# The projection's bias added by GpSimd in an earlier stage, setup tables by copies, corner loads moved

**Trace summary.** The page is one execution under the profiler, slowest core; times in us unless marked ns, Lnnn a source line. Parts: engine busy times, 40 slices in busy tenths (PEclk is TensorE's granted clock), DMA queues, the critical chain, the costliest instruction groups (busy, mean ns, idle before and its releaser), DMA issues. The chain is left out here.

```text
span 6161.1 us, 121405 instructions
## 1 busy us (share of the span) xinstructions
PE 5858.3 (95%) x37810; PEld 3443.7 (56%) x37810; DVE 4348.2 (71%) x8484; ACT 3276.4 (53%) x6740; POOL 4318.2 (70%) x1447
## 2 busy tenths in 40 slices
PE   2999999799999999999999999999999999986999
PEld 1777777455555555555555555555555555533566
DVE  1667666677777777777777777777777877736540
ACT  1554555166666666666666666666666666641222
POOL 0333333388888888888888888888888888864453
PEclk9999999699999999999999999999999999996999
DMA  2232322311011001101100110110111000024432
GB/s 47 85 101 98 100 98 95 101 35 35 17 36 33 27 25 37 36 17 36 33 27 25 37 35 17 36 33 27 25 36 35 16 17 17 15 65 126 119 89 45
DMA packets 199805, 297.69 MB, mean 48 GB/s; under 512 B 40436, under 2 KB 164614, under 8 KB 196230
## 3 DMA queue, kind: packets, MB, share of 16 engines
q1 hardware_dynamic: 184206, 269.32, 15.4%
q0 software_dynamic: 12432, 19.38, 1.6%
q10 hardware_dynamic: 2664, 2.62, 0.2%
HBM read 166.35 MB, written 124.51 MB: 47 GB/s over the span
## 5 line engine op out<-in xcount | busy, mean ns | idle before, releaser
L1283 DVE TENSOR_REDUCE tops<-ps_m 128x1 f32<-128x448 f32 (+1 forms) x5600 | 3120.2, 617 | 903.3 <-PE ps_m L1186 854.0
L1259 ACT ACTIVATE prob<-ps_s 128x448 f32<-128x448 f32 (+1 forms) x5600 | 2613.2, 548 | 1746.2 <-PE ps_s L1122 1713.5
L1092 POOL TENSOR_TENSOR tile_sum<-prob 128x1792 f32<-128x1792 f32 x448 | 1802.9, 4024 | 655.2 <-ACT prob L1259 655.0
L1122 PE MATMUL ps_s<-queries,keys 97*128 97x448 f32 (+1 forms) x5600 | 2197.5, 397 | 12.7 <-ACT prob L1259 7.4
L1186 PE MATMUL ps_m<-keys,queries 96*128 96x448 f32 (+1 forms) x5600 | 2090.6, 380 | 36.3 <-DMA keys<-k_parts 21.0
L1092 POOL TENSOR_TENSOR tile_sum<-tile_sum,prob 128x1792 f32<-128x1792 f32 x448 | 1807.2, 4034 | 31.8
L1122 PEld LDWEIGHTS ps_s<-queries,keys 97*128 97x128 f32 (+1 forms) x5600 | 1042.4, 187 | 1152.1 <-ACT prob L1259 659.9
L1138 PE MATMUL ps_o<-prob,values 128*32 128x448 f32 x11200 | 1341.9, 551 | 3.0 <-ACT prob L1259 1.2
L1186 PEld LDWEIGHTS ps_m<-keys,queries 96*128 96x128 f32 (+1 forms) x5600 | 1062.0, 190 | 240.7 <-DVE tops L1283 85.8
L1138 PEld LDWEIGHTS ps_o<-prob,values 128*32 128x32 f32 x11200 | 226.6, 108 | 379.0 <-issue 244.8
L1150 PE MATMUL ps_d<-tile_sum,ones 128*32 128x448 f32 x3584 | 420.2, 541 | 3.2 <-POOL tile_sum L1092 3.2
(11 more groups left out here) (182 smaller groups left out, 4118.6 us busy)
## 6 DMA issues: line engine op xcount, KB each, us to landing
queries<-q_parts SPq DMA_DIRECT2D x288, 160.0 KB, 3.3
keys<-k_parts SPq DMA_DIRECT2D x96, 392.0 KB, 6.9
xT<-in_x SPq DMA_DIRECT2D x56, 224.0 KB, 3.2
hidden<-h SPq DMA_DIRECT2D x28, 448.0 KB, 3.3
q_parts<-hi SPq DMA_DIRECT2D x56, 224.0 KB, 1.9
q_parts<-lo SPq DMA_DIRECT2D x56, 224.0 KB, 1.9
k_parts<-hi SPq DMA_DIRECT2D x56, 224.0 KB, 1.9
k_parts<-lo SPq DMA_DIRECT2D x56, 224.0 KB, 1.9
```

What stands on the lines that cost most here:

```text
L1092: nc.gpsimd.tensor_tensor(tile_sum[k % 2][:, :, :], left, prob[:, t % SLOTS, :, :], ALU.add).then_inc(summed, 1)
L1122: mm = nc.tensor.matmul(o[:, 0:CH], keys[x.u][:, j, at:at + k], queries[x.v][:, j, own:own + CH], start=True, stop=not last, skip_group_ch ...
L1259: nc.scalar.activation(prob[0:k, t % SLOTS, j, :], ps_s[0:k, score_bank(x.hm, i), 0:CH], ACT.Exp).then_inc(exp_done, 1)
L1283: nc.vector.tensor_reduce(tops[0:rows, j, r - blocks[0], c:c + 1], ps_m[0:rows, e % MB, 0:CH], AX.X, ALU.max).then_inc(m_used, 1)
```

**Starting point.**

| what | value |
|---|---|
| time, median of 3 runs | 6173.44 us |
| profiled execution, its own time | 6163.06 us |
| its span in the profile | 6161.1 us |
| granted TensorE clock, mean | 0.979 |
| TensorE (PE) busy | 5858.3 us, 95% |
| VectorE (DVE) busy | 4348.2 us, 71% |
| ScalarE (ACT) busy | 3276.4 us, 53% |
| GpSimd (POOL) busy | 4318.2 us, 70% |

**Task.**

```python
# tokenizer: windows of 4 x 4, shifted, 8 heads
qkv = xt @ w1.T + b1
wei = einsum('bhijpe,bhijqe->bhijpq', Q, K) / scale
wei = wei + pos_emb[rel[..., 0], rel[..., 1]]
wei = wei.at[:, :, -1, :].add(row_mask)      # 0 or -inf
wei = wei.at[:, :, :, -1].add(col_mask)
h = einsum('bhijpq,bhijqe->bhijpe', softmax(wei), V) @ w2.T + b2

# full attention over 3136 tokens, 8 heads
q, k, v = layernorm(h) @ qkv_w + qkv_b
attn = q @ k.T * scale + rpb_table[i - j + 3135]   # index clipped to 126
h = h + softmax(attn) @ v @ proj_w + proj_b

# feed-forward for 1567 chosen tokens of each image
x = layernorm(h)
weights = x @ wr + br
sel = x[top_k(weights, 1568)[:1567]]
y = (gelu(sel @ w1 + b1) @ w2 + b2) * weights[sel]
h = h + x + scattered(y)
```

**Patch.** The bias of the attention's projection is no longer a matmul with a row of ones in the last stage. GpSimd adds it to the chunk's hidden rows in the first stage, in a new step `add_bias` with a tile `base` of its own, and `base` is what goes to DRAM. In the setup only the first table is placed piece by piece; the others are copied in DRAM and masked in larger pieces, and the skewed copies of the corner's edge are read from DRAM. The corner is loaded behind the first head's keys. In the last stage GpSimd's sum of a chunk waits for the offset of the next chunk, and `gates` stands behind `hidden` on VectorE.

```diff
-            sp.dma_start(d.win_bias.rearrange("v p k -> p v k"), neg[:, :, :]).then_inc(filled, 16)
-            sp.dma_start(d.negs, neg[0:28, 0, 0:28]).then_inc(filled, 16)
+            sp.dma_start(d.win_bias[0], neg[:, :]).then_inc(filled, 16)
+            sp.dma_start(d.negs, neg[0:GROUP // 2, 0:GROUP // 2]).then_inc(filled, 16)
             sp.wait_ge(filled, 32)

-            n = 0
-            for v in range(4):
-                for r in range(WS):
-                    for p in range(WS):
-                        src = view(d.pos_emb, (WS - 1 - r) * 7 + WS - 1 - p, [[0, 7], [7, WS], [1, WS]])
-                        dst = table(v, (r * HALFROW + p) * GROUP,
-                                    [[WS * GROUP + WS, 7], [HALFROW, WS], [1, WS]])
-                        sp.dma_start(dst, src).then_inc(placed, 16)
-                        n += 16
-            sp.wait_ge(placed, n)
-            half, m = GROUP // 2, 0
-            for v in (1, 3):
+            for r in range(WS):
+                for p in range(WS):
+                    src = view(d.pos_emb, (WS - 1 - r) * 7 + WS - 1 - p, [[0, 7], [7, WS], [1, WS]])
+                    dst = table(0, (r * HALFROW + p) * GROUP, [[WS * GROUP + WS, 7], [HALFROW, WS], [1, WS]])
+                    sp.dma_start(dst, src).then_inc(placed, 16)
+            sp.wait_ge(placed, 16 * WS * WS)
+            for v in (1, 2):
+                sp.dma_start(d.win_bias[v], d.win_bias[0]).then_inc(copied, 16)
+            sp.wait_ge(copied, 32)
+
+            def mask_blocks(v, done):
+                half = GROUP // 2
                 for off in (half * GROUP, half):
-                    for part in (0, 28):
-                        sp.dma_start(table(v, off + part * GROUP, [[GROUP, 28], [1, 28]]), d.negs).then_inc(masked, 16)
-                        sp.dma_start(table(v, off + part * GROUP + 28, [[GROUP, 28], [1, 28]]),
-                                     d.negs).then_inc(masked, 16)
-                        m += 32
-            sp.wait_ge(masked, m)
-            for v in (2, 3):
-                for r in range(WS):
-                    for a, b in ((26, 24), (24, 26)):
-                        dst = table(v, (r * HALFROW + a) * GROUP + b, [[GROUP, 2], [HALFROW, WS], [1, 2]])
-                        sp.dma_start(dst, view(d.negs, 0, [[28, 2], [2, WS], [1, 2]])).then_inc(masked, 16)
-                        m += 16
-            sp.wait_ge(masked, m)
+                    sp.dma_start(table(v, off, [[GROUP, half], [1, half]]), d.negs).then_inc(done, 16)
+
+            for a, b in ((26, 24), (24, 26)):
+                dst = table(2, a * GROUP + b, [[HALFROW * GROUP, WS], [GROUP, 2], [HALFROW, WS], [1, 2]])
+                sp.dma_start(dst, view(d.negs, 0, [[16, WS], [8, 2], [2, WS], [1, 2]])).then_inc(masked, 16)
+            mask_blocks(1, masked)
+            sp.wait_ge(masked, 64)
+            sp.dma_start(d.win_bias[3], d.win_bias[2]).then_inc(copied_again, 16)
+            sp.wait_ge(copied_again, 16)
+            mask_blocks(3, masked_again)
+            sp.wait_ge(masked_again, 32)

         @block.scalar
         def _(act):
             act.dma_start(rel[:, :], d.rpb).then_inc(rel_in, 16)
             act.wait_ge(edge_set, 1)

+            act.dma_start(d.edge, edge[:, :]).then_inc(edge_out, 16)
+            act.wait_ge(edge_out, 16)
             act.dma_start(view(d.skew, 0, [[128 * 257, NH], [257, 128], [1, 255]]),
-                          edge[:, :].unsqueeze(1).broadcast_to([NH, 128, 255])).then_inc(skewed, 16)
+                          view(d.edge, 0, [[255, NH], [0, 128], [1, 255]])).then_inc(skewed, 16)
...
+            sp.dma_start(bias_proj[:, :], view(d.b_proj, 0, [[0, QT], [1, C]])).then_inc(consts_in, 16)
...
-                if norm:
-                    sp.wait_ge(h_kept, ONE + 2 * (m - 1) + 2)
-                    sp.dma_start(d.h1[m - 1], h1[:, :, :]).then_inc(h_out, 16)
                 if units and not last:
                     load(m, 1)
                 if project:
                     for job in range(1, QK):
                         parts(m - 2, job)
+                if norm:
+                    sp.wait_ge(base_ready, ONE + m)
+                    sp.dma_start(d.base[m - 1], base[:, :, :]).then_inc(h_out, 16)
+                if project:
                     sp.wait_ge(v2_kept, ONE + 2 * (m - 2) + 2)
                     sp.dma_start(d.v[m - 2].rearrange("(i p) c -> p i c", p=QT), v2[:, :, :]).then_inc(v2_out, 16)
...
+            def add_bias(m):
+
+
+                pool.wait_ge(h_kept, ONE + 2 * m + 2)
+                pool.wait_ge(h_out, ONE + 16 * m)
+                nc.gpsimd.tensor_tensor(base[:, :, :], h1[:, :, :], bias_proj[:, :].unsqueeze(1).broadcast_to([QT, NQ, C]),
+                                        ALU.add).then_inc(base_ready, 1)
...
                 if units:
                     shift(4 * m + 2, 0)
+                if norm:
+                    add_bias(m - 1)
                 if project:
                     low(m - 2, 2)
...
             def keep_h(m, a, bank):
                 if a == 0:
-                    dve.wait_ge(h_out, ONE + 16 * m)
+                    dve.wait_ge(base_ready, ONE + m)
                     dve.wait_ge(xn_ready, ONE + NQ * m)
                 dve.wait_ge(h_ready, ONE + 2 * m + a + 1)
...
             first = Half(FIRST_ROUND, 0)
             load_queries(first)
-            for j in range(HG):
+            load_keys(first, 0)
+            load_corner(first)
+            for j in range(1, HG):
                 load_keys(first, j)
-            load_corner(first)
             load_values(first)
...
-            for k in range(2):
-                sp.dma_start(bias_row[:, k, :], view(d.b_proj, 0, [[0, 1], [1, C]])).then_inc(proj_in, 16)
...
-                sp.dma_start(h[m % 4][:, :, :], d.h1[m]).then_inc(h_in[m % 4], 16)
+                sp.dma_start(h[m % 4][:, :, :], d.base[m]).then_inc(h_in[m % 4], 16)
...
                 at = b % PAYS * TILES + NQ * i
                 pool.wait_ge(xn_ready, NQ * (m + 1))
+                if m + 1 < CHUNKS and CHUNK_AT[m + 1] + SCALE_BEHIND <= CHUNK_AT[m] + BASE_BEHIND:
+                    pool.wait_ge(off_ready, m + 2)
                 nc.gpsimd.tensor_tensor(h[m % 4][:, :, :], h[m % 4][:, :, :], pay[:, at:at + NQ, 0:C],
                                         ALU.add).then_inc(base_ready, 1)
...
             def hidden(m, a):
...
                     pe.wait_ge(a_in[m % 3], 32 * (m // 3 + 1))
                 if m > 0:
                     pe.wait_ge(p_kept, 2 * m - 1 + a)
-                nc.tensor.matmul(ps_p[0:QT, a, :], ones[0:1, :], bias_row[:, :, :].rearrange("p r c -> p (r c)"),
-                                 start=True, stop=False, skip_group_check=True)
                 for r in range(2):
                     for c in range(CT):
                         mm = nc.tensor.matmul(ps_p[0:QT, a, r * C:(r + 1) * C],
                                               aT[m % 3][:, c, (2 * a + r) * QT:(2 * a + r + 1) * QT], w_proj[:, c, :],
-                                              start=False, stop=(c == CT - 1), skip_group_check=True)
+                                              start=(c == 0), stop=(c == CT - 1))
                 mm.then_inc(p_ready, 1)
...
                 if x - SCALE_BEHIND in chunk_at:
                     offset(chunk_at[x - SCALE_BEHIND])
-                if x - GATE_BEHIND in chunk_at:
-                    gates(chunk_at[x - GATE_BEHIND])
                 if x in half_at:
                     m, a = half_at[x]
                     hidden(m, a)
                     if a:
                         moments(m)
+                if x - GATE_BEHIND in chunk_at:
+                    gates(chunk_at[x - GATE_BEHIND])
...
+    d.negs = scratch("negs", [GROUP // 2, GROUP // 2])
+    d.edge = scratch("edge_rows", [NH, 255])
     d.skew = scratch("skew", [NH * 128 * 257])
     d.corner = scratch("corner_parts", [G, 128, 2, HG, 128])
-    d.h1 = scratch("hidden1", [CHUNKS, QT, NQ, C])
+    d.base = scratch("hidden_and_bias", [CHUNKS, QT, NQ, C])
```

More of the change, by code:

```diff
@@ L70, in setup_tables @@
         sem = lambda n: ctx.enter_context(nc.semaphore(n))
-        neg = sb("neg", [GROUP, 4, GROUP])
+        neg = sb("neg", [GROUP, GROUP])
         rel = sb("rel", [NH, REL])
@@ L76, in setup_tables @@
         corner_lo = sb("corner_lo", [128, NH, 128], F32R)
-        neg_set, filled, placed, masked = sem("neg_set"), sem("filled"), sem("placed"), sem("masked")
+        neg_set, filled, placed, copied, masked, copied_again, masked_again = (
+            sem("neg_set"), sem("filled"), sem("placed"), sem("copied"), sem("masked"), sem("copied_again"),
+            sem("masked_again"))
+        edge_out = sem("edge_out")
         rel_in, edge_zero, edge_set, skewed, corner_in = (
@@ L138, in _ @@
         def _(dve):
-            nc.vector.memset(neg[:, :, :], NEG).then_inc(neg_set, 1)
+            nc.vector.memset(neg[:, :], NEG).then_inc(neg_set, 1)
```

(21 more changed lines are left out.)

**Estimate beforehand.** TensorE was taken as busy 95% of the span, with gains where it idles or works for nothing else. The terms 60 + 13 + 17 + 27 - 3 = 114 us gave 6060 us, range 6032 to 6092.

**Effect.** The edit saved 1.8% of the run time.

The changed kernel takes 6061.98 us, the median of four runs (6058.31 to 6064.94), against 6171.02 us for the kernel before in the same comparison. The ratio is 0.9823 with a 95% interval of 0.9811 to 0.9835: faster by 109 us, 1.8%. The profiled execution took 6058.31 us, its span (the time from its first to its last instruction) 6056.4 us.

What follows compares the result with a forecast made beforehand.

Steps and rivals of the forecast that it cites:

- the setup: Before TensorE's first matmul at 116.3 us: fewer placement and mask copies, gain about 60 us.
- one more load: In the setup: one more constant load gives back 1 us.
- the time of the tables: In the setup: at an estimated 2 to 4 us a step, the tables end near 36 us instead of 96.
- The corner: Start of the attention: TensorE's 14.4 us wait; behind three key loads instead of twelve, it comes about 13 us earlier.
- The opening of the last stage: Holding GpSimd's sum back, bias matmuls gone, gates behind hidden: some 17 us gained, the scatter unchanged.
- The feed-forward: Beside the up and down matmuls TensorE has no gaps; all 27.2 us of 48 bias passes come off.
- GpSimd's new sum: About 2.2 us in each of 28 chunks, falling into a 2.22 us gap; charged 2 us in all.
- The rival: New sum delays next shift and TensorE 4 us per chunk: 112 us, about 6172 us; chances 0.02 same, 0.02 slower.

**Why the prediction was right.**

The time was forecast at 6060 us and measured at 6061.98. The sum was right, but its terms were not: two gains were sized too small, two too large, and they nearly cancelled. That it came so near is luck.

The main cause of the 109 us is the setup. With the old setup put back in the changed kernel and all else kept, the time was 6126.84 us, 64.9 us more. TensorE had nothing to do until the tables stood in DRAM and the constants were loaded; from the last copy to the first matmul it is 22 us in both kernels (94.0 to 116.3 and 28.5 to 50.7), so the time off the tables moves the whole program. The next cause is the bias taken off TensorE: put back there, and GpSimd's sum taken out, the kernel took 6093.78 us, 31.8 us more. The rest, about 12 us, is read from the stretches of the traces and not shown by a run of its own: mostly the corner's place (6.4 us in the attention) and about 4 us beside the feed-forward that came without the bias's removal.

The setup was forecast to give 60 us less 1 us for one more load, and gave 65.6. The term that was off is the time of the tables, forecast to end near 36 us, where the last copy issued at 94.0 us in the kernel before counted as 96. The last one is now issued by 28.5 us. Of the 6.6 us by which the gain was too small, 3.7 are the price of a placement: 1.01 us by the rows of 64, 0.78 us in the 16 that are left (12.43 us). The rest is about 1 us each: the copies and masks behind them took 13.1 us where the forecast, counted to the last issue, left about 14; the placements began at 2.9 us instead of 3.9; and the 1 us of the load does not show.

The corner was forecast to come 13 us earlier and to move the attention by as much. It came 14.5 us earlier in the attention: its first use stands 3.6 us behind the first score instead of 18.2. But the loads behind it then ended the waits. TensorE waited 3.2 us and 1.4 us for the keys of the next heads and 1.5 us for VectorE, and the attention became only 6.4 us shorter (2.3 to 6.4 us in the traces of all seven kernels with the corner moved). The failed step is to count a removed wait as a gain without asking what lands next.

The opening of the last stage was forecast to give 17 us, by the hold (GpSimd's base sum waits for the offset of the next chunk), the order (gates behind hidden on VectorE) and the bias together, and gave 24.8. That GpSimd's sum stretched the offset was right: in the kernel before ten of the sixteen offsets took 2.1 us, each started within 0.2 us of a sum, and with the hold all sixteen took 0.16. With the hold alone taken away the opening grew by 14 us. There, however, the sum held up mostly the gate (2.01 us instead of 0.23, ten times) and only three offsets: what the sum costs depends on which of VectorE's operations stands beside it, and the prediction had only the offset in view. Nor do the parts add up one by one. With hold and order kept and the bias back on TensorE, the opening took 194.1 us, as before the change (194.8): 8.2 us were won ahead of the search of the first image and 7.5 lost from there on. In that search, at a granted clock of 0.56 (5510 to 5540 us of that run), a bias matmul takes 2.0 us between two counts, and with gates behind hidden the longest wait for the counts was 6.8 us instead of 4.9. With the bias gone and gates ahead of hidden the opening took 178.0 us, with everything 170.0. The bias taken off without hold and order was not run.

The feed-forward was forecast to give back all 27.2 us of its bias passes, since TensorE had no gaps there. The stretch became 12.7 us shorter, of which 8.9 belong to the bias by the run that put it back. That TensorE was full was right, but for a first wait of 13.6 us for its rows and 8 us of short ones: the passes run a second time beside it cost 27.1 us more. The failed step is to take the price of adding work for the gain of removing it. With the passes gone TensorE waits about 11 us more, mostly for the counts and for the tally of the search, and its busy time there fell by only 19.6 us (436.3 to 416.7). Behind the wait for the tally, 5.7 us long, its granted clock had a mean of 0.60 for 10 us, mostly the lower level of 1.2 GHz, so that what is left of its work took longer. The chain of waits leads from the tally back through the gate and the root to GpSimd's scatters. A run that moved the root ahead of the base sum was to test this, but there the base sum held up the offset again by 2.13 us and the kernel took 6071.81 us, so the queue as the cause stays argued from the trace.

GpSimd's new sum was charged 2 us for all rounds, because it fits into a gap of 2.22 us; the first stage became 4.8 us longer. The rows bear the gap out where it counts: the rounds follow each other after 34.53 us in both kernels. In the second round, the first that has the sum, it costs more: that round took 31.77 us before and 36.14 after; in the other runs it took 34.98 to 36.21 us with the sum and 31.77 and 33.39 us without it. So one round lost 4.4 us and the steady ones nothing. The rival, in which the sum delays every round by 4 us, is thereby refuted.

**What to carry to other kernels.**

Work in front of the first instruction of the busiest engine counts one for one: 64 small placements were cut to 16, the rest copied as whole tables, and 32 mask copies cut to 6, for 65 us. The page "DMA: Bandwidth & Descriptors" of the Trainium skill says in its "Rules for kernel authors" to coalesce many small transfers; the trace agrees, the two copies of a table taking 2.8 us together to the next step where 16 placements took 15.1.

A full engine proves that added work costs its time, not that removed work returns it; before counting on it, look for the chain that comes next, here the search and, as the trace has it, GpSimd's queue. And a step that measures as nothing can have won in one part of a stretch what it lost in the next: hold and order without the bias's removal gave 0.7 us of opening, 8.2 won ahead of the search and 7.5 lost from there on, and with the bias gone taking either away cost 14 and 8 us. So divide the stretch before you call a step worthless, and try it again when its neighbours have changed.

**What the runs showed of the hardware.**

Several of VectorE's operations stand still while GpSimd's sum runs. A product of 0.27 us took 2.4 us beside the new sum of 2.39 us, and VectorE's busy time in the line of these products rose from 54.9 to 113.5 us over the first stage, without one microsecond of delay in the steady rounds. The offset did the same beside the base sum, 2.13 us beside 2.16 in the run with the root moved ahead. Both read two inputs from SBUF. But an operation with one input can be held up too: the gate, with one input and one number for each partition, took 2.01 us instead of 0.23 ten times in the run without the hold, and in the changed kernel the cast `hi` took 1.80 us once instead of 0.39. Two operations were not held up: the statistics, which read one input from SBUF, took 0.41 us with and without a sum beside them, and `hidden`, which reads one of its two inputs from PSUM, 0.69 us.

This agrees with the page "SBUF — State Buffer" of the Trainium skill, in "SBUF: two separate sides", by which GpSimd's operations and those of VectorE that have two SBUF inputs, or run in a mode that uses two ports, share an exclusive port pair that is held for a whole instruction. Whether the gate and the cast ran in such a mode, no trace here shows.

The busy time of the tables leaves out waits for other engines, but it holds this standstill: a raised busy share of VectorE beside GpSimd can be waiting, and where it lies off the path it costs nothing.
